# A three-stage transformer kernel: the final layer norm and the preparation of each layer's feed-forward weights are moved into the passes of the layers

**Profile.** How to read it: one execution, slowest core, us unless ns; L and a number is a source line. 1 busy time by engine, 2 the same in 40 slices (tenths; PEclk the granted TensorE clock), 3 DMA queues, 4 the chain that set the end, 5 groups by cost and what they waited for, 6 DMA issues and landing times.

```text
span 2075.6 us, 94754 instructions
## 1 busy us (share of the span) xinstructions
PE 1894.7 (91%) x35512; PEld 1559.6 (75%) x35512; DVE 1562.9 (75%) x3105; ACT 1442.9 (70%) x3337; POOL 1166.1 (56%) x1208
## 2 busy tenths in 40 slices
PE   5599999468999999999999999999999999999993
PEld 3488888346787878888787887778787887878872
DVE  4444444666888888888888888888888888888883
ACT  1155555355787878788787877878877887877871
POOL 1011111365667676766767676676767667676661
PEclk7699999769999999999999999999999999999996
DMA  4000000022222222222232222322223222222220
GB/s 128 3 6 5 3 5 5 19 54 75 68 76 66 74 76 73 71 69 74 70 78 73 69 74 69 80 69 73 72 67 82 69 71 73 71 70 69 75 68 26
DMA packets 178533, 125.43 MB, mean 60 GB/s; under 512 B 67413, under 2 KB 177214, under 8 KB 178238
## 3 DMA queue, kind: packets, MB, share of 16 engines
q1 hardware_dynamic: 178494, 124.93, 23.4%
HBM read 24.66 MB, written 1.05 MB: 12 GB/s over the span
## 4 chain that ended last, share of the span: by engine, by line
PE 60%; DVE 16%; issue 13%; ACT 4%; POOL 1%; DVEq 1%; DMA 0%; ACTq 0%; POOLq 0%; SPq 0%
PE psum L1601 6%; PE psum L1689 6%; PE psum L1603 5%; DVE rt L988 5%; PE psum L1602 5%; PE psum L1626 4%; PE psum L1672 4%; PE psum L1680 4%; PE psum L1648 4%; PE psum L1720 4%; DVE lnx L1065 3%; PE psum L1552 3%; PE psum L1559 2%; PE psum L1659 2%; DVE ssq L996 2%
## 5 line engine op out<-in xcount | busy, mean ns | idle before, releaser
L708 POOL TENSOR_TENSOR ra<-rt 128x512 f32<-128x512 f32 x384 | 492.5, 1283 | 433.1 <-DVE rt L988 433.0
L988 DVE TENSOR_TENSOR rt<-psum,rot_tab 128x1024 f32<-128x1024 f32 x384 | 468.2, 1219 | 135.5 <-ACT sq L1279 135.5
L716 POOL TENSOR_TENSOR qks<-ra,rn 128x512 f32<-128x512 f32 x384 | 392.9, 1045 | 69.3 <-ACT rn L1320 64.4
L1601 PE MATMUL psum<-wh,xTh 128*128 (+1 forms) x576 | 281.0, 488 | 3.0 <-DVE rt L988 0.8
L996 DVE TENSOR_REDUCE ssq<-sq 128x8 f32<-128x512 f32 x384 | 259.2, 675 | 0.0
L1279 ACT ACTIVATE sq<-psum 128x512 f32<-128x512 f32 x384 | 230.0, 599 | 27.1 <-PE psum L1603 21.7
L1626 PE MATMUL psum<-ident,qks 128*128 128x128 f32 x1536 | 237.7, 278 | 0.8 <-POOL qks L716 0.6
L1284 ACT ACTIVATE qkT<-psum 128x512 f32<-128x512 f32 x384 | 231.6, 603 | 2.5 <-PE psum L1626 2.3
L1603 PE MATMUL psum<-wh,xTl 128*128 (+1 forms) x576 | 229.8, 399 | 0.0
L1689 PE MATMUL psum<-wo,oT 128*128 (+1 forms) x1536 | 220.4, 287 | 8.4 <-issue 2.7
L1602 PE MATMUL psum<-wl,xTh 128*128 (+1 forms) x576 | 227.5, 395 | 0.0
(11 more groups left out here) (159 smaller groups left out, 4140.7 us busy)
## 6 DMA issues: line engine op xcount, KB each, us to landing
vw<-v SPq DMA_DIRECT2D x1152, 65.0 KB, 2.0
vw<-v SPq DMA_DIRECT2D x384, 32.5 KB, 1.8
wst<-in_w_qkv_chunks SPq DMA_DIRECT2D x57, 192.0 KB, 2.3
xin<-x SPq DMA_DIRECT2D x100, 32.0 KB
xin<-x SPq DMA_DIRECT2D x100, 31.8 KB
wo<-in_w_o_chunks SPq DMA_DIRECT2D x48, 64.0 KB, 2.4
lnz<-x SPq DMA_DIRECT2D x96, 31.8 KB
wkv<-in_L_xattn_Wkv SPq DMA_DIRECT2D x1, 2048.0 KB, 10.3
```

The lines of the kernel that those rows point to most:

```text
L708: pool.tensor_tensor(halves(ra[:, ab, :]), halves(rt[:, ab, 0, :]), halves(rt[:, ab, 1, :])[:, :, ::-1, :], ALU.add).then_inc(add_done, 1)
L716: pool.tensor_tensor(qks[:, ab, :].rearrange("p (g d) -> p g d", d=DH), ra[:, ab, :].rearrange("p (g d) -> p g d", d=DH), rn[:, ab, :].uns ...
L988: dve.tensor_tensor(rt[:, ab, :, :].rearrange("p c (a h d) -> p c a h d", h=HQ, d=DH), qk_bank.rearrange("p (a h d) -> p a h d", h=HQ, d=D ...
L1601: pe.matmul(ps, xh, whi, start=True, stop=False)
```

**Old kernel.**

- median of 3 runs: 2074.8 us (2073.15 to 2075.99)
- profiled execution, its own time: 2077.68 us
- its span in the trace: 2075.6 us
- PE busy: 1894.7 us (91%)
- DVE busy: 1562.9 us (75%)
- ACT busy: 1442.9 us (70%)
- POOL busy: 1166.1 us (56%)
- chain of waits, by engine: PE 60%, DVE 16%, issue 13%, ACT 4%, POOL 1%
- granted clock of TensorE, mean: 0.959

**Computes.**

```python
def ffn_layer(x, g, bln, W1, b1, W2, b2):
    mu = x.mean(-1, keepdims=True)
    var = ((x - mu) ** 2).mean(-1, keepdims=True)
    xn = (x - mu) / jnp.sqrt(var + 1e-05) * g + bln
    hg = xn @ W1 + b1
    a, gate = jnp.split(hg, 2, -1)
    return a * jax.nn.gelu(gate, approximate=False) @ W2 + b2
...
def _L0_ffn_ref(x, ...):
    for i in range(6):
        x = attn_layer(shift_tokens(x), Wqkv[i], q_scale[i], k_scale[i], Wo[i]) + x
        x = ffn_layer(shift_tokens(x), ln_g[i], ln_b[i], W1[i], b1[i], W2[i], b2[i]) + x
    return x
...
x = _layernorm(x + _L0_ffn_ref(x, ...), axis=-1)
```

**Modification.** The final normalisation is taken out of its own loop after the passes. In the last six passes of the loop and in the two drain passes (`ending`), VectorE forms the sum with `ybuf`, its statistics and the variance at the end of unit 2 for the pair whose residual has just been added; GpSimd takes the power -0.5 in its unit 2; VectorE applies mean and factor at the end of unit 3 into `ybuf`, and the pair is stored from there. The upper half of `lnz` holds the sum. The steps between passes are gone: the copy of a layer's vectors is made in every pass, in unit 3 ahead of `ff_stats`; the high and low parts of the hidden weights are made in the pass 8l + 1 (`turn`), ScalarE at the end of its unit 2 and GpSimd at the end of its unit 3; the DMA queue issues the load of that layer's first weights at unit 0 of the same pass, and of its second weights right behind it. `turn` and `ending` passes are copies of the pass body of their own. Declarations of the new semaphores and the removal of a constant are left out below.

```diff
@@ -128,6 +128,7 @@
         self.n = t + (1 - back)
         self.batch = bound((t * PAIR + (B - PAIR * back)) % B, B - PAIR)
         self.layers = ((t - back) >> 3) + 1
+        self.layer = bound((t - back) >> 3, LAYERS - 1)
         self.slot = bound(((t - back) >> 3) & 1, 1)
 
 
@@ -139,19 +140,22 @@
     return not isinstance(t, int) or 0 <= t - back < PASSES
 
 
-def passes(eng, body, between=None):
-
-    for t in range(2):
-        body(t)
-    if between is None:
+def passes(eng, body, turn=None, ending=None):
+
+
+
+    body(0)
+    if turn is None:
+        body(1)
         with eng.Fori(2, PASSES) as t:
             body(t)
     else:
+        turn(1)
         with eng.Fori(0, LAYERS - 1) as l:
-            between(l)
-            with eng.Fori(0, LPASS) as g:
+            with eng.Fori(0, LPASS - 1) as g:
                 body(l * LPASS + (g + 2))
-        between(LAYERS - 1)
+            turn(l * LPASS + (LPASS + 1))
+        body = body if ending is None else ending
         with eng.Fori(0, LPASS - 2) as g:
             body(g + ((LAYERS - 1) * LPASS + 2))
     for t in range(PASSES, PASSES + 2):
@@ -190,6 +194,11 @@
         lns2 = sb("lns2", [P, D])
         lnb2 = sb("lnb2", [P, D])
         ybuf = sb("ybuf", [P, B, D])
+
+        fstat = sb("fstat", [P, PAIR, 6])
+        fmv = sb("fmv", [P, PAIR, 2])
+        fvar = sb("fvar", [P, PAIR])
+        frs = sb("frs", [P, PAIR])
 
         rot_cs = sb("rot_cs", [P, 2, 2, DH])
         qks_all = sb("qks_all", [P, LAYERS, 2, DH])
@@ -583,9 +598,28 @@
                 sp.sem_inc(sp_go, 1)
                 load_wq(bound(p + (LPASS + 1), LPASS * (LAYERS + 1)))
 
-            def body(p):
+            def next_w2(p):
+
+                if not isinstance(p, int):
+                    l = p >> 3
+                    sp.wait_ge(f_x, l * LPASS + (FCREDIT - LPASS))
+                    sp.sem_inc(sp_go, 1)
+                    sp.wait_ge(ld_w2, l * 48)
+                    sp.sem_inc(sp_go, 1)
+                    load_w2(bound(l, LAYERS - 1), bound(l & 1, 1))
+
+            def next_w1(p):
+
+                if not isinstance(p, int):
+                    sp.wait_ge(w1_split, p >> 3)
+                    sp.sem_inc(sp_go, 1)
+                    load_w1(bound(p >> 3, LAYERS - 1))
+
+            def body(p, turn=False, ending=False):
                 for k in range(UPER):
                     at = Unit(p, k)
+                    if turn and k == 0:
+                        next_w1(p)
                     if live(p, k, 0):
                         windows(at)
                         if at.half == 1 and not (isinstance(p, int) and p >= PASSES - 1):
@@ -596,33 +630,35 @@
                         load_z(Unit(p, -1), 1)
                     if k == 3 and live(p, k, 0):
                         next_weights(p)
-
-            def between(l):
-                if not isinstance(l, int):
-                    sp.wait_ge(w1_split, l + 1)
-                    sp.sem_inc(sp_go, 1)
-                    load_w1(l + 1)
-                    sp.wait_ge(f_x, l * LPASS + FCREDIT)
-                    sp.sem_inc(sp_go, 1)
-                    sp.wait_ge(ld_w2, l * 48 + 48)
-                    sp.sem_inc(sp_go, 1)
-                    load_w2(l + 1, bound((l + 1) & 1, 1))
+                    if k == 3 and ending:
+                        store(Ff(p, 2))
+                    if k == 0 and turn:
+                        next_w2(p)
 
             for b in range(2):
                 load_x(b, b)
             for b in range(2):
                 sp.wait_ge(x3_ps, b + 1)
                 load_x(b + 2, b)
-            passes(sp, body, between)
+            def store(ff):
+
+                sp.wait_ge(last_out, ff.n - (PASSES - LPASS))
+                sp.sem_inc(sp_go, 1)
+                sp.dma_start(ov[:, at_batch(ff.batch, PAIR), :], ybuf[:, at_batch(ff.batch, PAIR), :]).then_inc(st_out, 16)
+
+            def turn(p):
+                body(p, turn=True)
+
+            def ending(p):
+                body(p, ending=True)
+
             ov = out.rearrange("b p d -> p b d")
-            for g in range(GROUPS):
-                sp.wait_ge(ln_out, LN_FINAL + g + 1)
-                sp.dma_start(ov[:, g * G:(g + 1) * G, :], x[:, g * G:(g + 1) * G, :]).then_inc(st_out, 16)
+            passes(sp, body, turn, ending)
             sp.wait_ge(ld_wq, 16 * (LPASS + 1 + PASSES))
             sp.wait_ge(ld_w1, 16 * LAYERS)
             sp.wait_ge(ld_wo, 16 * (1 + PASSES))
             sp.wait_ge(ld_w2, 16 * 3 * LAYERS)
-            sp.wait_ge(st_out, 16 * GROUPS)
+            sp.wait_ge(st_out, 16 * LPASS)
 
 
         @block.gpsimd
@@ -727,7 +763,13 @@
             def first_half(ff, at):
 
                 pool.wait_ge(u_y, nu(at))
+                pool.sem_inc(pool_go, 1)
                 pool.tensor_copy(lnz[:, 0:PAIR, 0:64], x[:, at_batch(ff.batch, PAIR), 0:64]).then_inc(f_z0, 1)
+
+            def split_w1(p):
+
+                pool.wait_ge(w1_hi, (p >> 3) + 1)
+                pool.tensor_tensor(w1l[:, :], w1st[:, :], w1h[:, :].bitcast(F32), ALU.subtract).then_inc(w1_split, 1)
 
             def split_xf(ff):
 
@@ -752,13 +794,13 @@
                             xT_low(at.bpair, nx(at, 2))
                         if k == 2:
                             split_wq(p + LPASS, bound(((p >> 3) + 1) & 1, 1), bound(p % LPASS, LPASS - 1))
+                    if k == 2 and ending:
+                        pool.wait_ge(last_var, Ff(p, 2).n - (PASSES - LPASS))
+                        pool.tensor_tensor(frs[:, :], fvar[:, :], half[:, 0:PAIR], ALU.pow).then_inc(last_rs, 1)
                     if k == 3 and live_ff(p, 1):
                         rsqrt_of(Ff(p, 1).n + LN_FF)
-
-            def between(l):
-
-                pool.wait_ge(w1_hi, l + 1)
-                pool.tensor_tensor(w1l[:, :], w1st[:, :], w1h[:, :].bitcast(F32), ALU.subtract).then_inc(w1_split, 1)
+                    if k == 3 and turn:
+                        split_w1(p)
 
             for l in range(LAYERS):
                 for c in range(2):
@@ -766,9 +808,13 @@
                                        ).then_inc(tab_done, 1)
             xT_low(0, 1)
             xT_low(1, 2)
-            passes(pool, body, between)
-            with pool.Fori(0, GROUPS) as n:
-                rsqrt_of(n + (LN_FINAL + 1))
+            def turn(p):
+                body(p, turn=True)
+
+            def ending(p):
+                body(p, ending=True)
+
+            passes(pool, body, turn, ending)
 
 
         @block.vector
@@ -1042,6 +1088,10 @@
                 xs = x[:, at_batch(ff.batch, PAIR), :]
                 dve.tensor_tensor(xs, xs, YF.rearrange("p (j d) -> p j d", d=D), ALU.add).then_inc(f_x, 1)
 
+            def layer_vectors(ff):
+
+                dve.tensor_copy(vec[:, :].unsqueeze(1), vec_all[:, at_batch(ff.layer, 1), :]).then_inc(vec_done, 1)
+
             def ff_stats(ff):
 
                 dve.wait_ge(f_z0, ff.n)
@@ -1073,7 +1123,39 @@
                 dve.scalar_tensor_tensor(hT[0:cn, j, :], FABG[j][0:cn, 0:PAIR * P], b1a[0:cn, j:j + 1],
                                          hT[0:cn, j, :], ALU.add, ALU.mult).then_inc(f_h, 1)
 
-            def body(p):
+            def last_sum(ff):
+
+                n = ff.n - (PASSES - LPASS)
+                dve.wait_ge(f_x, ff.n + FCREDIT)
+                dve.sem_inc(dve_go, 1)
+                one = lnz[:, PAIR:2 * PAIR, :]
+                dve.tensor_tensor(one, x[:, at_batch(ff.batch, PAIR), :], ybuf[:, at_batch(ff.batch, PAIR), :], ALU.add
+                                  ).then_inc(last_z, 1)
+                dve.wait_ge(last_z, n)
+                dve.sem_inc(dve_go, 1)
+                for j in range(PAIR):
+                    ins = dve.bn_stats(fstat[:, j, :], lnz[:, PAIR + j, :])
+                ins.then_inc(last_stats, 1)
+                dve.wait_ge(last_stats, n)
+                dve.sem_inc(dve_go, 1)
+                for j in range(PAIR):
+                    ins = dve.bn_aggr(fmv[:, j, :], fstat[:, j, :])
+                ins.then_inc(last_mv, 1)
+                dve.wait_ge(last_mv, n)
+                dve.tensor_scalar(fvar[:, :].unsqueeze(2), fmv[:, :, 1:2], lneps[:, 0:1], None, ALU.add
+                                  ).then_inc(last_var, 1)
+
+            def last_apply(ff):
+
+                dve.wait_ge(last_rs, ff.n - (PASSES - LPASS))
+                for j in range(PAIR):
+                    b = bound(ff.batch + j, B - 1)
+                    ins = dve.tensor_scalar(ybuf[:, at_batch(b, 1), :].rearrange("p o d -> p (o d)"),
+                                            lnz[:, PAIR + j, :], fmv[:, j, 0:1], frs[:, j:j + 1],
+                                            ALU.subtract, ALU.mult)
+                ins.then_inc(last_out, 1)
+
+            def body(p, turn=False, ending=False):
                 for k in range(UPER):
                     if k == 2 and live(p, k, 3):
                         take_oT(Unit(p, k - 3))
@@ -1104,26 +1186,24 @@
```

(59 more changed lines are left out.)

**Predicted.** TensorE was taken as over 90% busy in the layers, with the chain of waits mostly through it and VectorE. 2074.8 - 14.9 - 8 + 1 + 7 = 2059.9, set at 2058.5 us for overhang caught by idle time; range 2051 to 2065.

**Outcome.** Slower: a run takes 0.58% more time than it did.

The changed kernel takes 2084.85 us (median of 6 runs, 2081.29 to 2093.16) against 2073.98 us for the kernel before (6 runs, 2070.18 to 2075.99): a ratio of 1.0058, 95% interval 1.004 to 1.0077. It is 0.6% slower. The forecast was 2058.5 us.

What follows compares the result with a forecast made beforehand.

Steps and rivals of the forecast that it cites:

- 0.41 us of idle time: Inside every pass, ahead of a VectorE rotation: idle time taken as room for the vector copy of about 0.2 us.
- the other terms of the forecast: All but the every-pass copy: tail gain 14.9 us, layer turns gain 8 us, last six full passes cost about 7 us.
- The step that failed: VectorE inside the passes: the small vector copy in every pass, about 0.2 us, is free or costs 1 us in all.
- The tail: After the last residual: 18.9 us of normalising four groups shrinks to 4.0 us for the last pair, gaining 14.9 us.
- The layer turns: Six turns where TensorE stands still 1.72 us, 10.3 us in all; splits move into gaps, gaining 8 us.
- VectorE's extra work in the last passes: Last six full passes: sum, statistics and apply stick out about 0.9 and 0.4 us; 6 times 1.1, about 7 us.
- The strongest way to a slower kernel: Copy exposed in 48 passes (10 us), last six paying 2.7 us each (16 us), turns losing their gain: about 2086 us.
- the other two losses: In the slower case: six last passes each pay their whole 2.7 us (16 us); turns lose their gain to GpSimd.

**Why the prediction was wrong.**

The main cause of the measured outcome is the copy of a layer's vectors, which the change makes in every pass ahead of the statistics. It was forecast at 0.2 us, hidden in 0.41 us of idle time, 1 us in all. It takes 0.90 us, because it waits for GpSimd's running multiplication. None of that is hidden, and it lengthens the pass from 32.6 to 33.4 us. Added alone to the kernel before, it takes that from 2078.0 to 2114.1 us (+36.1); made once a layer, with all the rest of the change kept, the kernel takes 2054.1 us on the same chip (-23.9; the other terms of the forecast came to -15.9).

**The step that failed** is "the small vector copy, about 0.2 us, ahead of a rotation that has 0.41 us of idle time: free, or 1 us in all". About 0.2 us is what the copy takes at the layer turns of the kernel before (0.16 to 0.17 us), where it came behind GpSimd's multiplications and its short subtraction (at the last turn the copy starts at 1820.96, and the subtraction ends at 1821.00). Where the change puts it, GpSimd is in the second of its multiplications. Moved behind the statistics, past the multiplications, the copy took 0.16 us; a `tensor_reduce` in its place, beside the multiplication, took 0.15. A row of the kernel before had already shown the effect, and was used without being read that way: its `tensor_scalar` for the variance took 0.41 us from 1985.39 and ended at 1985.80, right behind GpSimd's subtraction at 1985.78, while the same instruction takes 0.23 us where GpSimd is idle (at 1139.16 in the kernel after). The page *SBUF — State Buffer* of the Trainium skill states the rule in its section "Who interferes with whom": copies and `tensor_scalar` of VectorE can take a port pair that it shares with GpSimd, whoever comes first keeps it for its whole instruction, and a `tensor_reduce` never takes it on trn2. For GpSimd's multiplications and its subtraction the traces agree: the copy takes 0.90 us beside the multiplications, 0.40 beside the subtraction in the one pass where it meets it, 0.16 behind both, and the reduce 0.15 beside the multiplications. In one place they differ from the rule, and the measurement decides: at four layer turns of the kernel before the copy took its 0.17 us in the midst of GpSimd's 1.02 us power of four values a partition (1031.77 to 1032.79, the copy at 1031.94) and did not wait for its end. So not every running instruction of GpSimd holds the copy up; which part of the power would is open.

**The idle time was no room at all.** The forecast took the 0.41 us of idle time ahead of the rotation, which the profile puts down to ScalarE's squares, for time in which the copy could hide. But the rotation starts 0.84 us behind the start of the variance's instruction in the kernel before (1131.47 and 1132.31, an ordinary pass), and 0.84 us behind it in the kernel after (1139.16 and 1140.00), although the copy has put that instruction 0.81 us further from the residual. The squares had ended 0.32 us before the rotation in the kernel before (1131.99). So whatever goes in ahead of the variance is paid in full. That the 0.84 us is VectorE's own issuing is what the profile says in the kernel after; no run changed it. With the copy of 0.16 us behind the statistics the pass was 32.8 us, 0.2 longer than in the kernel before, and the kernel took 2061.0 us, 6.8 more than with the copy once a layer: even at the length that the forecast gave it, the copy is not "free, or 1 us in all". With the reduce, which put the variance's instruction 0.07 us later, it was 32.7.

**The tail** was forecast to give 14.9 us and gave 16.1 (21.8 us from the last residual to the end before, 5.7 after). The mechanism was right. Up to the end of the last apply it took 3.3 us where 4.0 was forecast (the wait for GpSimd's power was 0.81 us, not 1.12), and what lies behind that took 2.4 us, 2.8 before.

**The layer turns** were forecast to give 8 us of 10.3. It was more. In the kernel before the pass with the turn is 34.9 us in the middle layers, 2.3 longer than its neighbours, and TensorE waits 2.09 us in it for ScalarE's exponential. The 1.72 us of the forecast came from the last turn, where the pass is only 1.7 longer. After the change the two passes around a middle turn take 33.09 and 33.85 us, together 0.14 more than two ordinary ones of 33.4: 2.2 us saved. With 3.1 at the second turn and 0.8 at the last one, the five turns that lie between two feed-forward residuals save 10.5 us; the first turn lies ahead of them. GpSimd's 1.65 us subtraction does push its two additions back at a turn, and VectorE's apply with them:

```profile
1842.15 1.65 POOL L772 TENSOR_TENSOR w1l<-w1st,w1h 128x682 fp32r<-128x682 f32 x1
...
1843.76 2.51 POOL L744 TENSOR_TENSOR ra<-rt 128x512 f32<-128x512 f32 x2
...
1844.92 2.43 DVE L1115 TENSOR_SCALAR lnx<-lnz,lnmv,lnrs 128x128 f32<-128x128 f32 x2
```

(timeline of the kernel after at its last turn). The apply takes 2.43 us there and 1.18 in an ordinary pass; it runs beside the two additions and the multiplication that follows them (from 1846.23, 1.02 us each), and ends at 1847.35. With the reduce in the copy's place the turn's pass is 0.56 us longer than its neighbours; that is an estimate of what the moved splits still cost when the pass is not already stretched.

**VectorE's extra work in the last passes** was forecast at 1.1 us a pass. These passes are 34.45 us against 33.4 for the ordinary ones of the same kernel, 1.05 more, and 1.1 more with the copy made once a layer. The next rotation comes 0.84 us later behind the sum and statistics, where 0.9 was forecast, and 0.2 later behind the apply, where it was 0.4. The total of that term was right.

**The strongest way to a slower kernel** had named the copy exposed in all 48 passes, but at 10 us; the measured price was about 36, and the other two losses in it did not come. That its 2086 us lie close to the measured 2084.85 is chance.

**The traced difference adds up.** From one feed-forward residual to the next: 0.81 us more in 45 passes, +36.3; 1.05 more in the last five of them, +5.2; the five turns -10.5; the first of these passes, which took 33.8 us in both kernels, -0.8; the two drain passes +3.1. Behind the last residual -16.1, ahead of the first one -1.4. That is +15.8 us for a difference of 15.7 between the two spans. The drain passes go with TensorE's granted clock, and no run separates that from the change: they took 43.7 us at a mean granted clock of 0.84 before and 46.8 us at 0.78 after, but 42.4 us at 0.88 with the change and the copy once a layer.

**What to carry to other kernels.**

Price a VectorE instruction at the moment where it will stand, not from a row where GpSimd happened to do something else: in this kernel a copy of 8 values a partition cost 0.90 us beside GpSimd's 1.04 us multiplications and 0.16 us a few instructions later. Work done once a layer does not belong in every pass merely because it is tiny; if it must, a `tensor_reduce` over an axis of one element brought the same values over in 0.15 us beside the same multiplications. An idle stretch that the profile puts down to another engine need not be room: here a rotation started 0.84 us behind the start of an earlier instruction of its own engine, whatever came before that. Look at when the named releaser had ended.

**What the runs showed of the hardware.**

The wait for GpSimd appears in the profile as busy time of VectorE: the copy's row says 0.90 us and no idle time. What gives it away is its end, 1138.34 us in the pass shown, beside the end of GpSimd's multiplications, 1138.31, the same in 46 passes within 0.04 us, and the spread in the view of the line, 166 ns shortest and 900 ns median for one shape.

The effect was seen with the `tensor_copy` and the `tensor_scalar` with fp32 operands in on-chip memory; `tensor_reduce` took 0.15 us in the same place. On GpSimd's side it was seen with the multiplications of 512 values a partition and the subtraction of 128, and not with the power of four. That copies and `tensor_scalar` share their reason was read from their ends and not tried by a run of its own for the `tensor_scalar`.
